# Cross-attention in one core: maximum products moved among the projections, loops written out

### What does this kernel compute?

```python
qh = _split_heads(layer_norm(q, ln_q_g, ln_q_b) @ w_q.T)
kh = _split_heads(layer_norm(k, ln_k_g, ln_k_b) @ w_k.T)
vh = _split_heads(layer_norm(v, ln_v_g, ln_v_b) @ w_v.T)
scores = jnp.einsum('bhqp,bhkp->bhqk', qh, kh) / jnp.sqrt(jnp.float32(P_S))
attn = jax.nn.softmax(scores, axis=-1)
ctx = jnp.einsum('bhqk,bhkp->bhqp', attn, vh)
ctx = ctx.transpose(0, 2, 1, 3).reshape(b, q_l, H_S)
out = ctx @ w_fc.T + b_fc
return q + out
```

### What does the change do?

The engine loops are written out as Python loops. The fifteen pairs of maximum products that come ahead of the first score product stand among the projections of batches 1, 2 and 3 on TensorE, and their reductions among the statistics and rests on VectorE; before, the first two pairs stood between the end of batch 2's and the start of batch 3's projections, and the others began with batch 3's keys. From batch 1's keys on, the projections use four PSUM banks (0, 1, 6, 7) in turn, as banks 2 to 5 hold maximum products. Each part of q and k is written to DRAM once (before, one of the two was written twice), and read back in twice as many DMAs. LEAD goes from 28 to 30, the maximum transpose from tile 10 of a unit to tile 8. The value product of a group comes behind the last score tile of the next group; before, behind the second tile of the group after that.

```diff
-LEAD = 28
-LAG = 2
-MT_AT = TILES - 6
-SLOTS = [e for m in range(TILES * UNITS) for e in ([("max", m // TILES)] if m % TILES == MT_AT else []) + [("tile", m)]]
+ALL = TILES * UNITS * B
+LEAD = 30
+MT_AT = 8
+SLOTS = [e for m in range(ALL) for e in ([("max", m // TILES + 1)] if m % TILES == MT_AT and m < ALL - TILES else [])
+         + [("tile", m)]]
 RING = {slot: n % 3 for n, slot in enumerate(SLOTS)}
+FIRST = [("x", 0), ("q", 0), ("c", 0), ("k", 0), ("v", 0), ("x", 1), ("c", 1), ("q", 1)]
+LATER = [("k", 1, 0), ("k", 1, 1), ("v", 1, 0), ("x", 2, 0), ("x", 2, 1), ("v", 1, 1), ("c", 2, 0), ("c", 2, 1),
+         ("q", 2, 0), ("q", 2, 1), ("k", 2, 0), ("k", 2, 1), ("v", 2, 0), ("x", 3, 0), ("x", 3, 1), ("v", 2, 1),
+         ("c", 3, 0), ("c", 3, 1), ("q", 3, 0), ("q", 3, 1), ("max", 0, 0), ("k", 3, 0), ("k", 3, 1), ("v", 3, 0),
+         ("v", 3, 1)]
+OLD_BANK = {"x": 0, "c": 2, "q": 4, "k": 6, "v": 4}
+BANK = {(kind, b, k): OLD_BANK[kind] + k for kind, b in FIRST for k in range(2)}
+BANK.update({slot: (0, 1, 6, 7)[n % 4] for n, slot in enumerate(LATER)})
+ORDER = [(kind, b, k) for kind, b in FIRST for k in range(2)] + LATER
 EPS = 1e-5
 SCALE = float(HD) ** -0.5
-QPARTS = ((0, 0, 2), (2, 1, 1))
-KPARTS = ((0, 2), (2, 1))
-
-EARLY_OUT = {(11, 3): (0, 0), (13, 3): (0, 1), (QUADS, 0): (0, 2)}
-EARLY_PAIRS = 2
+QROWS = ((0, 0, 1), (1, 0, 2))
+KROWS = ((0, 0, 2), (2, 0, 1))
+
+EARLY_OUT = {(B * QUADS - 5, 3): (0, 0), (B * QUADS - 3, 3): (0, 1), (B * QUADS, 0): (0, 2)}
...
+        def wait_ring(eng, slot):
 
             n = SLOTS.index(slot)
-            for k in range(1, len(SLOTS)):
-                other = SLOTS[(n - k) % len(SLOTS)]
-                if last and n >= k and other == ("max", UNITS - 1):
-                    continue
-                if RING[other] == RING[slot]:
-                    return other, n - k < 0
-
...
+            if n < 3:
                 return
+            kind, k = SLOTS[n - 3]
             if kind == "tile":
-                eng.wait_ge(s_exp, TILES * UNITS * (b - 1 if wraps else b) + k + 1)
+                eng.wait_ge(s_exp, k + 1)
             else:
-                eng.wait_ge(s_mtev, UNITS * (b - 1 if wraps else b) + k + 2)
+                eng.wait_ge(s_mtev, k + 1)
+
+        def wait_first(eng, slot):
+
+            own = [e for e in ORDER[:ORDER.index(slot)] if BANK[e] == BANK[slot]]
+            if own:
+                kind, b, k = own[-1]
+                if kind == "x":
+                    eng.wait_ge(s_tev, 6 * b + k + 1)
+                elif kind == "c":
+                    eng.wait_ge(s_tev, 6 * b + k + 5)
+                elif kind in "qk":
+                    eng.wait_ge(s_rest, 4 * b + 2 * "qk".index(kind) + k + 1)
+                elif kind == "v":
+                    eng.wait_ge(s_vev, 2 * b + k + 1)
+                else:
+                    eng.wait_ge(s_mtev, 1)
...
+                    rows = (q_rows, k_rows)[k // 2]
+                    sp.dma_start(rows[b, k % 2].rearrange("c d h t -> (d h) c t"),
+                                 parts[:, k, :, :].bitcast(F32)).then_inc(s_pw[k], DMA)
 
             def load_stacks(b, g):
 
-                wait_alone(sp, "sp", s_pw[g // 2], 2 * DMA * (b + 1))
-                wait_alone(sp, "sp", s_pw[2 + g // 2], 2 * DMA * (b + 1))
-                for rows, dst in ((q_rows, qs), (k_rows, ks)):
+                wait_alone(sp, "sp", s_pw[g // 2], DMA * (b + 1))
+                wait_alone(sp, "sp", s_pw[2 + g // 2], DMA * (b + 1))
+                for rows, dst, pieces in ((q_rows, qs, QROWS), (k_rows, ks, KROWS)):
                     own = rows[b, g // 2].rearrange("r d (u c i) t -> r d u c i t", u=2, i=2)
                     for i in range(2):
-                        src = own[:, :, g % 2, :, i].rearrange("r d c t -> (r d) c t")
-                        sp.dma_start(dst[SIDE * i:SIDE * i + ROWS, g].bitcast(F32), src).then_inc(s_load[g], DMA)
+                        for to, part, n in pieces:
+                            src = own[part:part + n, :, g % 2, :, i].rearrange("r d c t -> (r d) c t")
+                            first = SIDE * i + HD * to
+                            sp.dma_start(dst[first:first + HD * n, g].bitcast(F32), src).then_inc(s_load[g], DMA)
...
+            max_rows(0, mt_first)
             first_parts(B - 1, (2, 3))
...
+            values(B - 1, 0)
+            values(B - 1, 1)
+            for m in range(ALL):
+                u, q = m // TILES, m // G
+                if m % TILES == MT_AT and u + 1 < UNITS * B:
+                    max_rows(u + 1, mt_ps[RING["max", u + 1]])
+                act.wait_ge(s_st, m + 1)
+                if m % G == 0 and q >= 4:
+                    act.wait_ge(s_pv, q - 3)
+                nc.scalar.activation(probs[:, q % 4, m % G, :], st_ps[RING["tile", m]], ACT.Exp, scale=SCALE)\
+                  .then_inc(s_exp, 1)
+                if m % TILES == G - 1 and u:
+                    unit_output(u - 1)
+            unit_output(UNITS * B - 1)
...
+            max_pair(0)
+            statistics(3, 0)
+            max_pair(1)
+            statistics(3, 1)
+            max_pair(2)
+            rest_of(2, 0)
+            dve.wait_ge(s_sd, 2 * 2 + 4)
+            inverse_std(slice(0, 2 * T), 5 * 2 + 10)
+            normalise(3, 0)
+            max_pair(3)
+            rest_of(2, 1)
+            max_pair(4)
+            rest_of(2, 2)
+            max_pair(5)
+            rest_of(2, 3)
+            normalise(3, 1)
+            max_pair(6)
+            max_pair(7)
+            max_pair(8)
+            max_pair(9)
+            rest_of(3, 0)
+            max_pair(10)
+            rest_of(3, 1)
+            max_pair(11)
+            rest_of(3, 2)
+            max_pair(12)
+            rest_of(3, 3)
+            for p in range(13, ALL // 2):
+                max_pair(p)
+                if p >= 2 * T * UNITS and p % (2 * T * UNITS) == 2 * T * UNITS - 1:
+                    recip(p // (2 * T * UNITS) - 1)
...
+                if n == 0:
+                    pe.wait_ge(s_tev, 6 * 1 + 6)
+                elif n == 2:
+                    pe.wait_ge(s_rest, 4 * 1 + 2)
+                elif j % 2 == 0:
+                    pe.wait_ge(s_red, n // 2 - 1)
...
+            def quad(q):
+
                 for j in range(G):
...
+                    m = G * q + j
+                    u = m // TILES
+                    if m % TILES == MT_AT and u + 1 < UNITS * B:
+                        wait_ring(pe, ("max", u + 1))
+                        max_transpose(u + 1, mt_ps[RING["max", u + 1]])
+                    score_tile(m)
+                    if m + LEAD < ALL:
+                        max_tile(m + LEAD)
+                    if j == G - 1 and q:
+                        values_product(q - 1)
+                    if (q, j) in EARLY_OUT:
...
+            projection(0, 1, 0)
+            projection(0, 1, 1)
+            values(0, 0)
+            transposes(1, 0)
+            values(0, 1)
+            transposes(1, 1)
+            projection(1, 0, 0)
+            projection(1, 0, 1)
+            projection(1, 1, 0)
+            projection(1, 1, 1)
+            values(1, 0)
+            transposes(2, 0)
             pe.wait_ge(s_ones, 2)
...
+            max_two(0)
+            values(1, 1)
+            max_two(1)
+            transposes(2, 1)
+            projection(2, 0, 0)
+            max_two(2)
+            projection(2, 0, 1)
+            max_two(3)
+            projection(2, 1, 0)
+            max_two(4)
+            projection(2, 1, 1)
+            max_two(5)
+            values(2, 0)
+            max_two(6)
+            transposes(3, 0)
+            values(2, 1)
+            max_two(7)
+            max_two(8)
+            transposes(3, 1)
+            max_two(9)
+            projection(3, 0, 0)
+            projection(3, 0, 1)
+            max_two(10)
+            pe.wait_ge(s_ib, 1)
+            wait_first(pe, ("max", 0, 0))
+            max_transpose(0, mt_first)
+            projection(3, 1, 0)
+            max_two(11)
+            projection(3, 1, 1)
+            max_two(12)
+            values(3, 0)
+            max_two(13)
+            values(3, 1)
+            max_two(14)
+            pe.wait_ge(s_vones, 1)
+            pe.wait_ge(s_rest, 4 * B)
             pe.wait_ge(s_vev, 2 * B)
...
+            for q in range(B * QUADS):
+                quad(q)
+            output_tile(*EARLY_OUT[B * QUADS, 0])
+            values_product(B * QUADS - 1)
```

More of the change, by code:

```diff
@@ L108, in build @@
         ps = stack.enter_context(nc.psum_tensor("ps", [P, 8, S], F32))
[L111 to L113 removed]
+        bank = [ps[:, k] for k in range(8)]
         st_ps = [ps[:, k] for k in (0, 1, 7)]
         mx_ps = [ps[:, 2 + 2 * k:4 + 2 * k] for k in range(2)]
[L116 removed]
         pv_ps = ps[:, 6]
         fc_ps = [[ps[:, k, 0:DM] for k in own] for own in ((4, 5, 2, 3), (0, 1, 7, 6))]
[L119 removed]
+        mt_ps = [own[:, 0:P // 2].bitcast(BF16)[0:MROWS * G * T, :] for own in st_ps]
```

(178 more changed lines are left out.)

106 lines of the change are left out of this document (29 added, 77 removed).

### What did one profiled run look like?

The page is one execution under the profiler, slowest core; times in us unless marked ns, Lnnn a source line. Parts: engine busy times, 40 slices in busy tenths (PEclk is TensorE's granted clock), DMA queues, the critical chain, the costliest instruction groups (busy, mean ns, idle before and its releaser), DMA issues.

```text
span 267.9 us, 5124 instructions
## 1 busy us (share of the span) xinstructions
PE 246.5 (92%) x1316; PEld 109.4 (41%) x1316; DVE 208.6 (78%) x292; ACT 180.5 (67%) x348; POOL 55.4 (21%) x112
## 2 busy tenths in 40 slices
PE   8699999999799999989999898899998999899995
PEld 2347484635334333433333332333333233233484
DVE  4899897588987888887888887898888789606066
ACT  2265765761267978878788886887878788788500
POOL 9603030002320210202112021020215422100062
PEclk9799999999858999999999999999999999999999
DMA  6859999991572461743426253662653651121355
GB/s 201 299 176 384 329 268 403 406 305 44 201 159 72 90 139 60 165 103 83 118 68 162 60 142 106 154 138 75 147 105 84 168 111 45 41 75 51 108 194 211
DMA packets 28383, 41.87 MB, mean 156 GB/s; under 512 B 3792, under 2 KB 11984, under 8 KB 28368
## 3 DMA queue, kind: packets, MB, share of 16 engines
q1 hardware_dynamic: 28368, 41.70, 54.0%
HBM read 22.32 MB, written 18.97 MB: 154 GB/s over the span
## 4 chain that ended last, share of the span: by engine, by line
PE 60%; ACT 13%; DVE 9%; DMA 8%; issue 5%; SPq 3%; DVEq 0%; ACTq 0%; POOL 0%; POOLq 0%
PE ps L710 18%; PE ps L722 18%; ACT probs L485 11%; PE ps L646 8%; DMA qs<-m_rows 7%; PE ps L735 5%; PE ps L692 5%; PE ps L666 3%; SPq L211 3%; DVE neg_max L555 3%; PE ps L639 2%; DVE xn L539 2%; DVE stats L511 1%; DMA xin<-x 1%; DVE parts L547 1%
## 5 line engine op out<-in xcount | busy, mean ns | idle before, releaser
L555 DVE TENSOR_REDUCE neg_max<-ps 128x2 f32<-128x1024 f32 x128 | 151.5, 1220 | 27.5 <-PE ps L692 27.3
L485 ACT ACTIVATE probs<-ps 128x512 f32<-128x512 f32 x256 | 135.7, 604 | 35.7 <-PE ps L710 30.2
L710 PE MATMUL ps<-qs,ks 51*128 51x512 f32 x256 | 96.6, 463 | 12.2 <-ACT probs L485 8.3
L692 PE MATMUL ps<-ks,qs 48*128 48x512 f32 x256 | 94.0, 480 | 1.9 <-DVE neg_max L555 1.7
L710 PEld LDWEIGHTS ps<-qs,ks 51*128 51x128 f32 x256 | 43.7, 190 | 79.6 <-ACT probs L485 65.3
L722 PE MATMUL ps<-probs,v_st 128*32 128x512 f32 x512 | 68.9, 611 | 0.7 <-ACT o_sb L471 0.3
L692 PEld LDWEIGHTS ps<-ks,qs 48*128 48x128 f32 x256 | 40.8, 189 | 12.9 <-DVE neg_max L555 7.4
L344 POOL TENSOR_TENSOR m_parts<-neg_max,zeros 128x16 bf16<-128x16 f32 x16 | 3.5, 221 | 156.1 <-DVE neg_max L555 156.1
L419 ACT ACTIVATE lnT<-ps,lnc 128x512 f32<-128x512 f32 x24 | 16.9, 775 | 7.2 <-PE ps L639 7.0
L722 PEld LDWEIGHTS ps<-probs,v_st 128*32 128x32 f32 x512 | 10.6, 108 | 18.8 <-ACT probs L485 12.2
L427 ACT ACTIVATE parts<-ps 128x512 fp32r<-128x512 f32 x16 | 9.6, 599 | 12.8 <-PE ps L646 9.7
(11 more groups left out here) (44 smaller groups left out, 135.8 us busy)
## 6 DMA issues: line engine op xcount, KB each, us to landing
qs<-q_rows SPq DMA_DIRECT2D x32, 192.0 KB, 3.6
ks<-k_rows SPq DMA_DIRECT2D x32, 192.0 KB, 4.6
q_rows<-parts SPq DMA_DIRECT2D x8, 512.0 KB, 5.1
k_rows<-parts SPq DMA_DIRECT2D x8, 512.0 KB, 5.1
unit_out<-o_sb SPq DMA_DIRECT2D x16, 256.0 KB, 2.1
cin<-context SPq DMA_DIRECT2D x4, 512.0 KB, 4.4
q_rows<-parts SPq DMA_DIRECT2D x8, 256.0 KB, 5.3
k_rows<-parts SPq DMA_DIRECT2D x8, 256.0 KB, 5.1
```

The costliest lines, as they stand in the source:

```text
L485: nc.scalar.activation(probs[:, q % 4, s % G, :], st_ps[RING["tile", m]], ACT.Exp, scale=SCALE)\
L555: nc.vector.tensor_reduce(neg_max[:, g, :, h, t], scores, AX.X, ALU.max, negate=True).then_inc(s_red, 1)
L692: r = nc.tensor.matmul(bank[:, i, :], qs[own, g, j // 2, bass.ts(t, P)], ks[own, g, j // 2, :], start=True, stop=True)
L710: nc.tensor.matmul(st_ps[RING["tile", m]], ks[own, g, j // 2, bass.ts(t, P)], qs[own, g, j // 2, :], start=True, stop=True).then_inc(s_st, 1)
```

### How long did it take before?

| what | value |
|---|---|
| time, median of 3 runs | 271.64 us (270.92 to 271.66) |
| profiled execution, its own time | 269.7 us |
| its span | 267.9 us |
| TensorE matmul busy (PE) | 246.5 us (92%) |
| VectorE busy (DVE) | 208.6 us (78%) |
| ScalarE busy (ACT) | 180.5 us (67%) |
| first score product | 73.9 us |
| mean granted clock of TensorE | 0.975 |

### Faster or slower?

The kernel now needs 2.9% less time.

The changed kernel takes 264.98 us (median of five executions, 262.51 to 269.23) against 271.64 us: a ratio of 0.971, 95% interval 0.9654 to 0.9767. That is faster by 6.7 us. The profiled execution took 269.21 us, at a mean granted clock of 0.962, and the ratio leaves it and one like it out; the three others took 262.51 to 264.98 us, at 0.981 to 0.993. So its rows are read here for the order of work and for the stretches at full clock, not for its total.

What follows compares the result with a forecast made beforehand. TensorE and VectorE were taken to bound the kernel in turn up to the first score product, then a TensorE-ScalarE chain. Gains 4.0 + 1.5 + 1.5 + 0.7 + 0.3 = 8.0 us off 271.6 gave 263.6 us, range 259.5 to 269.0.

Steps and rivals of the forecast that it cites:

- A start earlier by 4.0 us, from VectorE's 5.8 idle us between 40 and 60 us: Ahead of the first score product: fifteen reductions spread over batches 1 to 3's projections fill VectorE's idle time, gaining 4.0 us.
- 1.5 us from a smaller fall of the clock: From 74 to 80 us: a denser start makes the fall to 1.2 GHz less likely; half of its 3 us cost.
- 1.5 us from the maximum rows that come earlier: Score loop: transposing two tiles earlier removes TensorE's 2.7 us wait for maximum rows; some returns as exponential waits, leaving 1.5.
- 0.7 us from the loop ends: Loop ends: 0.6 us on the chain that nothing fills, between 123.31 and 123.93 us, three times; 0.7 us net gain.
- TensorE's 7.4 us of waits for ScalarE's exponentials stay: Score loop: these waits stay at 7.4 us, since the ring of three and one value product per four tiles stay.
- 0.3 us at the end: After the last score: one group less of value products trails, but output products fill that time; 0.3 us gain.
- The strongest way to the other side: Among projections: maximum products waiting for VectorE or banks stall TensorE 0.5 us at ten of fifteen pairs; 274 us; slower 0.08.

### Why was the prediction right, and where its steps failed?

The forecast was 263.6 us (259.5 to 269.0), the measured time 264.98: faster, and near. Its sum did not come about as it was put together.

The main cause of the measured 6.7 us is the loops and what stood at their ends. With the engine loops written out, the ring of score banks counted through all batches and the exponentials waiting only for the value product three groups back, and with every other part of the change left out, the kernel took 264.85 us, a ratio of 0.9708 to the kernel before; the whole change has 0.971. At one and the same mean clock of 0.981 the kernel before had a span of 269.9 us (one execution), that kernel 262.6 (two) and the changed kernel 263.2 (one). Twelve units of the score loop, at full clock, went from 133.94 to 128.53 us there and to 128.40 us with the whole change. Of these 5.41 us, writing out the loops gave 1.99, the shorter wait for value products 1.95, and the ring 1.47.

The other parts about cancel in the time. Transposing two tiles earlier with the value product one group late brought the ratio to 0.984, and writing the parts once left it at 0.987. The whole change, which adds the new order ahead of the first score product and takes the reciprocals one unit later, has 0.971. That the new order makes up the difference is what is left by elimination and was not tried alone, and it rests on executions at other clocks: 0.968 to 0.981 with the old order; 0.981 to 0.993 in the three that the ratio counts with the new one, and 0.962 in its two others, of 269.2 us.

Point by point:

- *A start earlier by 4.0 us, from VectorE's 5.8 idle us between 40 and 60 us.* This step failed. The first score product started at 71.74 us instead of 71.18. Idle time of VectorE was not the thing to be won. TensorE worked without a gap from 40 to 60 us and for 13.17 of 15 us from there to 75, so from 40 us on there were at most 1.8 us to win, and one pair of maximum products more takes 0.44 of them (from 68.42 to 68.86 us in the changed kernel). The row of windows next to the one that gave the 5.8 gave the 1.8. What the new order did bring was not an earlier first score product. By what way it gains, and whether the 1.4 us by which its span is shorter at the same clock (one execution on either side) are its own, is open.
- *1.5 us from a smaller fall of the clock.* Not shown. In the profiled execution the level of 1.2 GHz lasted longer than before, some 13.5 us instead of 10.3 (estimates from the clock of the windows), although TensorE had waited only 0.8 us in all from 36 to 72 us, and it came back for some 3.4 us near the end. The 3 us that half was taken of were too small as well: 6 us at half the clock, where the windows on either side, at 0.81 and 0.90, held more of it. On the other side, two of the changed kernel's five executions, which were not traced, ran at 0.987 and 0.993, and none of the 20 executions of the kernel before with a clock on record was above 0.981. The Trainium skill, on the page "TensorE: Matmul & The Clock Gate", section "Loop structure matters more than you think", has long waits for DMAs between matmuls as what makes TensorE go cold; by that rule the denser start should have kept the clock up, and this trace does not agree: from 20 us on no gap of over 0.5 us stood ahead of the fall.
- *1.5 us from the maximum rows that come earlier.* TensorE's wait for these rows did go, but it had gone for the most part without the earlier transpose: with loops written out alone it fell from 2.7 to 0.6 us. SyncE then issued the two writes of the rows in 1.53 instead of 1.60 us and began up to 0.09 us sooner, which explains about half of what the units gained. The transpose two tiles earlier made a unit 11.42 us instead of 10.71 when it was put in alone, as ScalarE's two copies (a unit's output and the maximum rows) then stood one exponential apart; the value product one group late took them apart again, to 10.70. The two together gave 0.13 us over twelve units.
- *0.7 us from the loop ends.* That they cost time was right, and the size was off by far. It was read from one gap of 0.6 us on TensorE in the chain of waits. Comparing the lengths of the units would have shown three units of 11.84 to 11.98 us among others of 10.70 to 11.06, and the wait of 1.19 us on ScalarE beside it: 3.4 us in all for the boundaries, and 2.0 us more for the loops over the twelve units. The Trainium skill, page "Advanced Engine Details and Errata", section "Control Flow Timing", gives about 108 ns for a compare-and-branch. That is an order below the 1.1 us of a long unit, and the run agrees that the branch was not its cause: the long units stayed, at 11.84 us, with all branches gone.
- *TensorE's 7.4 us of waits for ScalarE's exponentials stay.* They were 6.4 us after, but not for the reason given, the ring of three and one value product per four tiles: with both kept, and the loops out and the two boundary waits mended, they were 3.8 us. The earlier transpose and the later value product brought them back to 6.2.
- *0.3 us at the end.* Wrong in sign: with the value product one group late the end was 1.6 us longer, from the last transpose to the last value product, tiles allowed for.
- *The strongest way to the other side*, TensorE held up behind maximum products: it waited 0.8 us from 36 to 72 us, not 0.5 us at ten places.

So the total was near by luck. The loop term was too small by some 4.7 us (0.7 against 5.4), and a start that did not come earlier by 4.0 us nearly balances it. The clock, the transposes and the end, 3.3 us in the sum, did not come as put either; what stands against them is the gain outside the twelve units, which no run places.

### What carries over to other kernels?

Measure one period of a steady loop many times and look for the periods that are longer: a difference between them names a wait at the boundary. The totals of TensorE's waits did not show it here; in ScalarE's list it stood as three waits of 1.2 us for value products. When a ring of buffers is laid over a loop, check that the loop's length is a multiple of the ring, and that a wait written for the general iteration is not cut off at the boundary to a stricter one. And the gain from moving work into one engine's idle time is bounded by the idle time of the engine that is full there.

### What was not expected of the hardware?

- Engine loops cost time in units that hold no loop end: 10.91 us on average for the nine ordinary units among the twelve before, 10.72 with loops written out. Between 123 and 150 us SyncE issues a pair of DMAs in 1.53 instead of 1.60 us, and GpSimd's step from the last maximum part to the next instruction went from 0.28 to 0.36 us down to 0.18.
- The granted clock fell to 1.2 GHz about the start of the score loop whether TensorE was busy for 4.70 us of the 6 from 68 to 74 us (before, where the fall began within them) or for 5.51 of 6 (after). Five executions of the changed kernel had mean clocks from 0.962 to 0.993 and spans from 267.4 to 260.7 us, so comparisons were made in units at full clock or at equal mean clock.
